# A finer-grained opening stage and a shifted order of row products in a Nyström attention kernel

### What is the reference?

```python
def nystrom(x):                       # x: layer-normalised, 2 x 2048 x 128; 16 heads of 8; 64 landmarks
    q, k, v = split(x @ Wqkv + bqkv); q = q * 8 ** -0.5
    q_l = q.reshape(b, h, 64, 32, 8).mean(axis=3)      # landmark = mean over 32 tokens
    k_l = k.reshape(b, h, 64, 32, 8).mean(axis=3)
    attn1 = softmax(q @ k_l.T); attn2 = softmax(q_l @ k_l.T); attn3 = softmax(q_l @ k.T)
    return (attn1 @ (pinv_6_steps(attn2) @ (attn3 @ v))) @ Wout + bout

xn = layernorm(hidden)
out = hidden + nystrom(xn) + ffn(xn)  # ffn: 6 layers, each local attention (16 heads of 64, window 32) and a gated MLP
```

### Which lines change?

The first DMA brings four token tiles instead of eight; the identity and the small constants, the attention's weights and its bias come next, then the other tokens, the slab, and the rest. The rotary constants come last, under a semaphore of their own. The statistics go in batches of 4, 12 and 6 tiles. The landmark sum is taken chunk by chunk. The low part of the keys is computed by VectorE straight from PSUM, and ScalarE's fp32 copy of the keys is gone. The landmark query is split into high and low at 128x64 and each part is then masked by heads, the high one by VectorE, the low one by GpSimd. GpSimd normalises the slab, and does the cast of the identity in the opening and that of the mask in the next stage; the slab's fp32 copy is loaded by DMA. Three memsets and the slab's query projection change their stage. In the third attention the landmark scores take three matmuls with split operands; the first eight maxima are taken two at a time; the first row products go in groups of 4, 4 and 2 units; and within a round the second unit's row products follow the first unit's, instead of both in step.

```diff
@@ opening: loads and GpSimd
-                        sp.dma_start(xtok[:, 0:8, :], src[:, 0:8, :]).then_inc(x_first, 16)
-                        sp.dma_start(xtok[:, 8:BT, :], src[:, 8:BT, :]).then_inc(x_in, 16)
-                        sp.dma_start(xtok[:, BT:, :], slab.rearrange("(n p) d -> p n d", p=P)).then_inc(x_in, 16)
-                        sp.dma_start(consts[:, :], const[:, 0:C_MASK]).then_inc(c_in, 16)
-                        sp.dma_start(mask32[:, :], const[:, C_MASK:]).then_inc(m_in, 16)
+                        sp.dma_start(xtok[:, 0:4, :], src[:, 0:4, :]).then_inc(x_first, 16)
+                        sp.dma_start(consts[:, C_IDENT:], const[:, C_IDENT:C_MASK]).then_inc(c_in, 16)
                         sp.dma_start(aw[:, :], a_wqkv).then_inc(a_in, 16)
                             sp.dma_start(ab[:, :], a_bqkv.rearrange("(k p) -> p k", p=P)).then_inc(a_in, 16)
+                        sp.dma_start(xtok[:, 4:BT, :], src[:, 4:BT, :]).then_inc(x_in, 16)
+                        sp.dma_start(xtok[:, BT:, :], slab.rearrange("(n p) d -> p n d", p=P)).then_inc(x_slab, 16)
+                        sp.dma_start(mask32[:, :], const[:, C_MASK:]).then_inc(m_in, 16)
...
+                        sp.dma_start(consts[:, 0:C_IDENT], const[:, 0:C_IDENT]).then_inc(r_in, 16)
...
-                        for n in range(CHUNKS):
-                            after(pool, a_kT, n)
-                            c = slice(n * CHUNK, (n + 1) * CHUNK)
-                            nc.gpsimd.tensor_tensor(kT_lo[:, c], kT[:, n % 2, :], kT_hi[:, c], ALU.subtract).then_inc(a_klo, 1)
+                        nc.gpsimd.tensor_copy(identb[:, :], ident)
+                        pool.wait_ge(s_newton, 3 * len(BATCHES))
+                        for g in (4, 5):
+                            at, count = GROUPS[g]
+                            after(pool, s_tr, g - 2)
+                            for t in range(at, at + count):
+                                last = nc.gpsimd.tensor_scalar(xn[:, g % 2, t - at, :], xtok[:, t, :], small[:, 0, t:t + 1], small[:, 4, t:t + 1],
+                                                               ALU.subtract, ALU.mult)
+                            last.then_inc(s_slab, 1)
+                        pool.wait_ge(a_split, 2)
+                        nc.gpsimd.tensor_tensor(qlb_lo[:, :, :], ql_lo[:, :].unsqueeze(1).broadcast_to([P, NH, NM]), heads, ALU.mult)
@@ opening: VectorE
-                        dve.wait_ge(x_in, 32)
-                        moments(1)
-                        normalise(0)
-                        normalise(1)
...
-                        dve.wait_ge(s_put, CHUNKS)
-                        nc.vector.tensor_reduce(xl[:, :], xb[:, :].rearrange("p (m l) -> p m l", l=NL), AX.X, ALU.add).then_inc(a_land, 1)
...
-                        nc.vector.tensor_tensor(qlb[:, :, :], ql[:, :].unsqueeze(1).broadcast_to([P, NH, NM]), heads, ALU.mult)\
-                            .then_inc(a_ql, 1)
...
-                        nc.vector.tensor_copy(qlb_hi[:, :, :], qlb[:, :, :]).then_inc(a_ql, 1)
...
-                        nc.vector.tensor_tensor(qlb_lo[:, :, :], qlb[:, :, :], qlb_hi[:, :, :], ALU.subtract).then_inc(a_ql, 1)
+                        def k_rest(n):
+                            after(dve, a_kT, n)
+                            c = slice(n * CHUNK, (n + 1) * CHUNK)
+                            nc.vector.scalar_tensor_tensor(out=kT_lo[:, c], in0=bank[2 + n % 2][:, :], scalar=ab[:, 1:2], in1=kT_hi[:, c],
+                                                           op0=ALU.add, op1=ALU.subtract).then_inc(a_klo, 1)
+                        def land(n):
+                            after(dve, s_put, n)
+                            m = slice(n * NM // CHUNKS, (n + 1) * NM // CHUNKS)
+                            nc.vector.tensor_reduce(xl[:, m], xb[:, n * CHUNK:(n + 1) * CHUNK].rearrange("p (m l) -> p m l", l=NL), AX.X, ALU.add)\
+                                .then_inc(a_land, 1)
                         dve.wait_ge(x_first, 16)
                         moments(0)
+                        deviations(0)
+                        normalise(0)
...
+                        dve.wait_ge(x_in, 16)
+                        moments(1)
+                        deviations(1)
                         normalise(1)
+                        dve.wait_ge(x_slab, 16)
+                        moments(2)
+                        k_rest(0)
+                        land(0)
+                        normalise(2)
+                        deviations(2)
+                        k_rest(1)
+                        normalise(3)
+                        land(1)
+                        k_rest(2)
+                        land(2)
+                        land(3)
...
+                        nc.vector.tensor_scalar(ql[:, :], bank[2][:, 0:NM], qscale / NL, ab[:, 0:1], ALU.mult, ALU.add).then_inc(a_ql, 1)
...
+                        nc.vector.tensor_copy(ql_hi[:, :], ql[:, :]).then_inc(a_split, 1)
...
+                        nc.vector.tensor_tensor(ql_lo[:, :], ql[:, :], ql_hi[:, :], ALU.subtract).then_inc(a_split, 1)
+                        nc.vector.tensor_tensor(qlb_hi[:, :, :], ql_hi[:, :].unsqueeze(1).broadcast_to([P, NH, NM]), heads, ALU.mult)
+                        k_rest(3)
@@ third attention: VectorE
+                        def maximum(q):
+                            c, s, g = unit_of(2 * q)
+                            after(dve, r_s, 2 * q + 1)
+                            nc.vector.tensor_reduce(nmz[:, c, s, :].rearrange("p (g z) -> p g z", z=32)[:, g:g + 2, 0], row_banks(q), AX.X,
+                                                    ALU.max, negate=True).then_inc(r_max, 2)
...
-                        for k in range(8):
-                            maximum(k)
+                        for q in range(4):
+                            maximum(q)
                         row_copy(0)
...
                         for h in range(ROUNDS):
+                            if h + 5 < ROUNDS:
+                                row_maximum(2 * h + 10)
                             if h % 4 == 3 and h // 4 + 1 < CHUNKS:
                                 row_copy(h // 4 + 1)
-                            for k in (2 * h + 10, 2 * h + 11):
-                                if k < 2 * ROUNDS:
-                                    maximum(k)
+                            if h + 5 < ROUNDS:
+                                row_maximum(2 * h + 11)
@@ third attention: TensorE
+                        def slab_queries():
+                            for k, c in enumerate(Q_PARTS):
+                                nc.tensor.matmul(bank[7 if k == 0 else 2][:, 0:c.stop - c.start], aw[:, 0:D], xq[:, c], start=True, stop=True)\
+                                    .then_inc(a_q, 1)
...
-                        pe.wait_ge(n_zero, 1)
-                        for q in range(5):
+                        for first, end in ((0, 4), (4, 8), (8, 10)):
                             for n in range(3):
-                                for i in range(2):
-                                    last = by_rows(2 * q + i, n)
+                                for k in range(first, end):
+                                    last = by_rows(k, n)
                                     if n == 2:
                                         last.then_inc(r_s, 1)
-                            if q == 2:
+                            if first == 0:
+                                slab_queries()
+                            if first == 4:
                                 landmark_scores()
...
-                                if n in (0, 1, 3) and h + 5 < ROUNDS:
-                                    for i in range(2):
-                                        last = by_rows(2 * h + 10 + i, (0, 1, 3).index(n))
-                                        if n == 3:
-                                            last.then_inc(r_s, 1)
+                                if n < 6 and h + 5 < ROUNDS:
+                                    last = by_rows(2 * h + 10 + n // 3, n % 3)
+                                    if n % 3 == 2:
+                                        last.then_inc(r_s, 1)
```

More of the change, by code:

```diff
@@ L347, in normalise @@
                             dve.wait_ge(s_newton, 3 * n + 3)
[L348 to L356, removed]
+                        def normalise(g):
+                            at, count = GROUPS[g]
+                            after(dve, s_tr, g - 2)
+                            for t in range(at, at + count):
+                                last = nc.vector.tensor_scalar(xn[:, g % 2, t - at, :], xtok[:, t, :], mean[:, t:t + 1],
+                                                               r[:, t:t + 1], ALU.subtract, ALU.mult)
+                            last.then_inc(s_norm, 1)
@@ L391, in _, with roots @@
                         nc.scalar.preload_act_table_set("natural_log_exp_and_others")
-                        for n, (first, end) in enumerate(BATCHES):
```

(38 more changed lines are left out.)

193 lines of the change are left out of this document (102 added, 91 removed).

### What did one profiled run look like?

One profiled execution on the slowest core, in us unless ns is written; L12 is line 12 of the kernel. 1 busy time (PEld: TensorE's weight loads), 2 busy tenths in 40 slices (PEclk: granted clock), 3 DMA queues, 4 the chain that ended last, 5 costly groups with the idle time before them and its releaser, 6 DMA issues.

```text
span 710.8 us, 26919 instructions; the slowest of 8 cores (707.7 to 710.8 us)
## 1 busy us (share of the span) xinstructions
PE 632.8 (89%) x10227; PEld 525.7 (74%) x10289; DVE 586.5 (83%) x1480; ACT 540.8 (76%) x1172; POOL 463.6 (65%) x462
## 2 busy tenths in 40 slices
PE   0879989678899999999999999999999989999897
PEld 0546679457778888888888887888888878887686
DVE  4757356488999899998999889999899989999984
ACT  1704534367788999889998899988999888888765
POOL 1330081488886788888788888888887866666431
PEclk9957999899999999999999999999999999999999
DMA  7600010232243332253322532244222422222200
GB/s 182 134 4 2 2 32 4 61 90 69 70 126 90 98 97 56 75 154 92 102 67 66 158 91 78 61 110 131 77 76 63 120 62 61 62 62 62 61 6 15
DMA packets 41551, 53.87 MB, mean 76 GB/s; under 512 B 13012, under 2 KB 19154, under 8 KB 41426
## 3 DMA queue, kind: packets, MB, share of 16 engines
q1 hardware_dynamic: 41426, 52.17, 27.2%
HBM read 19.31 MB, written 0.33 MB: 28 GB/s over the span
## 4 chain that ended last, share of the span: by engine, by line
PE 65%; issue 6%; ACT 4%; DVE 3%; POOL 1%; DVEq 0%; ACTq 0%; POOLq 0%
PE psum L1577 9%; PE psum L1564 8%; PE psum L1486 8%; PE psum L1446 6%; PE psum L1455 6%; PE psum L1448 5%; PE psum L1447 5%; PE psum L1524 4%; PE psum L1462 3%; PE psum L1547 3%; PE psum L1536 3%; PE psum L1617 1%; PE psum L1541 1%; DVE ss L1313 1%; ACT sq L1096 1%
## 5 line engine op out<-in xcount | busy, mean ns | idle before, releaser
L1243 DVE TENSOR_TENSOR rc<-psum,tab 128x512 f32<-128x512 f32 x124 | 85.7, 691 | 21.1 <-ACT sq L1096 9.8
L1025 POOL TENSOR_TENSOR rc<-rc,rs 128x512 f32<-128x512 f32 x62 | 79.3, 1280 | 35.2 <-DVE rs L1243 35.2
L991 POOL TENSOR_TENSOR qkn<-rc,r 128x512 f32<-128x512 f32 x62 | 64.8, 1045 | 53.2 <-DVE r L1367 53.2
L1446 PE MATMUL psum<-wqkv_hi,xs_hi 128*128 128x512 f32 x186 | 85.3, 459 | 7.2 <-DVE rs L1243 5.7
L1486 PE MATMUL psum<-kb,qb 64*32 64x64 f32 x3968 | 68.9, 219 | 17.8 <-issue 13.4
L1243 DVE TENSOR_TENSOR rs<-psum,tab 128x512 f32<-128x512 f32 x124 | 84.4, 681 | 0.0
L997 POOL TENSOR_TENSOR rc<-rc,rs 128x512 f32<-128x512 f32 x62 | 79.6, 1284 | 0.3 <-DVE rs L1243 0.3
L1039 POOL TENSOR_TENSOR e<-e,rden 128x512 f32<-128x512 f32 x62 | 64.8, 1045 | 21.4 <-DVE rden L1334 21.4
L1313 DVE TENSOR_REDUCE ss<-sq 128x16 f32<-128x1024 f32 x62 | 75.0, 1209 | 0.0
L1448 PE MATMUL psum<-wqkv_hi,xs_lo 128*128 128x512 f32 x186 | 74.6, 401 | 0.0
L1447 PE MATMUL psum<-wqkv_lo,xs_hi 128*128 128x512 f32 x186 | 74.2, 399 | 0.0
(11 more groups left out here) (213 smaller groups left out, 1673.8 us busy)
## 6 DMA issues: line engine op xcount, KB each, us to landing
v<-vtok SPq DMA_DIRECT2D x186, 128.0 KB
stage<-in_L_ffn_Wqkv SPq DMA_DIRECT2D x36, 256.0 KB, 3.1
v<-vtok SPq DMA_DIRECT2D x124, 64.0 KB, 2.0
wo_sb<-in_L_ffn_Wo SPq DMA_DIRECT2D x6, 512.0 KB, 5.3
w_sb<-in_L_ffn_W SPq DMA_DIRECT2D x6, 341.0 KB, 4.6
xtok<-in_hidden SPq DMA_DIRECT2D x2, 512.0 KB, 5.4
consts<-in_constants SPq DMA_DIRECT2D x1, 849.0 KB, 11.4
w_sb<-in_L_ffn_W SPq DMA_DIRECT2D x6, 128.0 KB
```

The source lines that it names most:

```text
L1025: nc.gpsimd.tensor_tensor(whole, whole, rs[:, u.half, 0, :, :, :].rearrange("p h f d -> p (h f d)"), ALU.add)\
L1243: last = nc.vector.tensor_tensor(out, by_head, tab[:, u.layer % 2, i, u.t:u.t + 1, :].rearrange("p t (f d) -> p t f d", f=2) .broadcast_to ...
L1446: nc.tensor.matmul(out_bank, xs_hi[:, u.slot, :], wqkv_hi[:, lb, c], start=True, stop=False)
```

### How fast was the old version?

| | before |
|---|---|
| median of 3 runs | 713.96 us (712.76 to 718.19) |
| profiled execution, its own time | 712.73 us |
| its span on the slowest core | 710.8 us (cores 707.7 to 710.8) |
| PE busy, share of the span | 632.8 us, 89% |
| DVE busy | 586.5 us, 83% |
| ACT busy | 540.8 us, 76% |
| POOL busy | 463.6 us, 65% |
| mean granted TensorE clock, core 0 | 0.973 |

### What did the forecast say?

The opening's chain, ending in VectorE's work at 38.24 us with nothing else running, was taken to pass its loss to the end. Net about 9 us there plus 2 us in the attention made 11 us: 703 us, range 695 to 709.

### Faster or slower?

New time over old: 0.985, so faster.

The changed kernel takes 702.67 us in the median (702.63 to 705.68, 4 runs) against 713.56 us before, a ratio of 0.985 with a 95% interval of 0.981 to 0.990. On another chip the same kernel measured 705.47 us against 712.72 us, 0.990 (0.988 to 0.992). The profiled execution took 702.70 us, with a span of 700.9 us on its slowest core, core 3 (cores 695.5 to 700.9 us).

A forecast was written before the change was run, and what follows sets the result against it.

The forecast's parts named there:

- The front of the opening: Start of the opening stage: four tiles first, chunk 0 worked before the rest arrives, slab statistics moved away; estimated 4 us gain.
- The landmark sum by chunk: Opening: the 2.27 us reduction becomes four parts, only one, about 0.6 us, staying at the end; 1.5 us gain.
- the copies behind it: Opening: the copies behind the landmark reduction leave VectorE; 1 us gain.
- Splitting before masking: Opening's end: 1.64 us cast and 2.44 us subtraction shrink to 64 columns, one masking on GpSimd beside VectorE; 2.5 us gain.
- The memsets ahead of the attention: Between the opening's end at 38.24 us and the attention's first product at 39.82 us: memsets go; 1.2 us gain.
- The slab queries' move: Slab queries go from the opening into the third attention, giving back about 1 us of the gain.
- a shorter low stretch: Third attention: TensorE's low-clock stretch shortened by some microseconds, counted only at the range's low end.
- The second unit's late row products: Third attention: running the second unit later, with first maxima merged, saves some 2 us of the 6.4 us weight-load wait.

### Why was the prediction right in its total and wrong in its parts?

The kernel went from 713.56 to 702.67 us, a ratio of 0.985 (0.981 to 0.990); 703 us was forecast. The main cause is a shorter path through the first two stages, in two parts of similar size, in the median of eight cores: the opening fell from 39.15 to 33.95 us, and the third attention from 51.65 to 47.5 us. In the opening, the landmark query was ready 1.7 us earlier behind the last large batch of statistics, VectorE's work behind it was 1.9 us shorter, the memsets' 1.15 us were gone, and that batch began 0.7 us earlier. In the attention, the later row products of a round's second unit were worth 2.6 us, and with the slab's queries in it the clock came back early on most cores, worth 2.2 us or more. The forecast was 9 us for the opening, with the queries' cost already taken off, and 2 us for the attention. The opening gave 3.8 us less than forecast, the attention 2.15 us more, and the pseudo-inverse 1.35 us that nobody had forecast. That the total came out within 0.4 us is luck: the errors cancelled.

**The front of the opening was forecast to give 4 us.** This term was much too large. The last large batch of statistics began 0.7 us earlier than before (10.9 against 11.6 us in the median), and from there the last copy of the sequence's tokens ended after 15.3 us both before and after. So chunk 0's early start shortened nothing behind it. Part of it lay unused: chunk 0's keys were in PSUM at 12.0 us and ScalarE took them at 15.87 us, because the second batch's roots stood ahead of them in its order. With one 1 MB load in place of the small first one, the first row product came 0.7 to 1.8 us later, against two profiles of the changed kernel.

**The landmark sum by chunk was forecast to give 1.5 us, and the copies behind it, taken off VectorE, 1 us.** The sum by chunk gave nothing. With the sum in one 2.29 us reduction again, the opening from the start of the last large batch of statistics took 22.0 us against 22.4 us, and the landmark products started after 17.3 us against 17.6 us. The trace of before already held the reason for both terms: on all eight cores the sum was ready at least 1.3 us before TensorE started the landmark products, and VectorE, its copies done, still idled 0.64 to 0.69 us for them. Work that becomes shorter ahead of an engine that is late anyway is off the path.

**TensorE's order around the landmark products was not in the forecast.** They started 1.4 us earlier than before, counted from the last large batch of statistics, and the landmark query could be read 1.7 us earlier. In the new order they stand ahead of the slab's last transposes instead of behind them. That this order is the cause is argued from the two traces; no run undid it.

**Splitting before masking was forecast to give 2.5 us.** It gave 1.0 to 1.3 us. The durations it was summed from, 1.64 us for the cast and 2.44 us for the subtract, held waiting: GpSimd worked beside them. With the old order put back in the changed kernel, where GpSimd is idle at that place, they took 0.69 and 1.23 us, and the opening grew by only 1.0 to 1.3 us. VectorE's whole tail, from the landmark query to its last operation, fell from 5.9 to 4.0 us; put back, it took 4.9 us. So about 0.9 us of it is the split. The other 1.0 us is a difference of two things that no run separates: GpSimd's key subtraction and bias addition, which ran beside these two operations before, had left, and VectorE had taken over key work in their place. The new order also has GpSimd's 2.81 us of masking beside VectorE's tail, where a 64-column cast took 0.92 us against 0.20 us alone.

**The memsets ahead of the attention were forecast to give 1.2 us.** This came true: the time from VectorE's last operation to the first row product fell from 1.58 us to 0.4 us. No run put them back alone, but before, the last memset ended right at the first row product on all eight cores.

**The slab queries' move was forecast to cost 1 us.** Its sign was wrong, and this is the largest error of mechanism. With the queries put back into the opening, the opening from the last large batch of statistics on grew by 1.7 to 2.0 us, and the attention grew by 2.2 to 2.4 us although 2.5 us of work had left it. The prediction held that TensorE would run at the lower clock in the attention as before, and kept a shorter low stretch for the low end of its range only. Instead the clock was back at 1.00 early on 14 of 16 profiled cores, in the middle of what had been one low stretch (on one of those it was at 1.00 from the stage's start as well). On none of 16 did it come back with the queries in the opening. In the kernel with one 1 MB load, the two cores without the break took 51.1 us for the attention, the other six 46.4 to 47.9 us. The time of the whole kernel shows less: 707.25 us with the queries in the opening against 705.47 us on the same chip, because the slowest core decides it.

The Trainium skill, TensorE: Matmul & The Clock Gate, Part 1, states that the point at which the clock rises differs from run to run for one kernel; the traces agree: in the first profile of the changed kernel cores 1 and 3 had the break, in the second, on another chip, these two had none and took 49.8 us for the attention.

**The second unit's late row products were forecast to give some 2 us.** This was right in mechanism and nearly in size. With the products in step again the stage took 50.1 us, 2.6 us more; four rounds at full clock took 9.48 us against 8.45 us, and the weight loads waited 5.0 us for the maxima against 0.8 us.

**The FFN layers were taken as unchanged**, which they are (581.35 and 581.65 us). The pseudo-inverse was not named and gave 1.35 us: six of eight cores of the kernel before had a short fall of the clock at its start, and 14 of 16 cores of the changed kernel had none.

The opening's 4.7 us of shorter chain are thus 1.7 us up to the landmark query, 1.9 us in VectorE's tail and 1.15 us at the stage's end, read from the traces. The queries are no further part of this sum. Before, ScalarE was done with them 1 us ahead of VectorE in the median; only in the shorter opening would they have ended the stage, and there they would have cost 1.7 to 2.0 us. In the attention the row order (2.6 us) and the queries' move (2.2 us or more) already add up to more than the 4.15 us gained, so that such figures, each from one part put back alone, do not add up exactly. The share of the merged maxima, of the new first row groups and of the three-matmul landmark scores was not measured apart.

The outcome depends on something per core that no run explains: one core in the unbroken stretch can set the time of all. In the changed kernel's second profile the slowest core had it (core 3, 704.2 us); in the first no core had it, and the slowest took 700.9 us. That this is the difference between 702.67 us on one chip and 705.47 us on another is likely but not shown, as the other executions have no trace.

### What carries over to other kernels?

Before a duration enters a sum, look at what ran beside it: here two VectorE operations under GpSimd's work showed about twice their own time, and their removal, forecast at 2.5 us, brought 1.0 to 1.3 us. Ask of each shortened piece whether its consumer would have been ready earlier: an idle stretch of 0.68 us right behind it in the old trace was the answer here. Parts put back one at a time do not add up to the whole gain; the moments of the critical path, read from both traces, do. Where TensorE's clock falls at a stage boundary, work moved behind the boundary may not be a plain cost, and with many cores the slowest one's clock decides; read it core by core.

### What did the runs show of the hardware?

TensorE can stay at the lower of its two clocks while busy nearly all of the time. With the queries in the opening the profile has it busy 6.0 of 6.0 us from 40 to 46 us at 0.50, and on all 8 cores the clock stayed there for over 20 us, while products with 32 rows, bf16 products and landmark scores ran. The Trainium skill, TensorE: Matmul & The Clock Gate, Part 1, calls the full clock the state of a busy array; the measurement here differs and decides.

Extra, unused TensorE work can shorten a stage on some cores: with four useless 128-row matmuls added, four of eight cores took 46.5 to 48.5 us for the attention against 49.5 to 49.8 us without them, and the other four 51.2 to 51.3 us. The kernel as a whole did not become faster by it (708.55 against 707.25 us).

A VectorE cast of 1,024 columns took 0.69 us with GpSimd idle and 1.64 us with GpSimd at work, a subtract of two SBUF tensors 1.23 and 2.44 us. The Trainium skill, SBUF — State Buffer, Who interferes with whom, says that the two engines share a pair of ports that is locked for a whole instruction; the trace agrees: the 0.92 us cast that takes 0.20 us alone began at 32.97 us and ended at 33.89 us, 0.05 us after GpSimd's 2.81 us masking from 31.03 us.
